# Direct sums by source for 60 of 125 columns, with the message in the weights

## The diff under test

Of 125 columns 60 are summed directly (before 20), and 65 scattered (before 105). The operands change places: the message, multiplied by a one-hot of the source's slot (8 slots of 16 features), is the 128x128 stationary operand, and a one-hot row over 13*128 = 1664 positions is the moving one, in four products of 416 columns (before four of 400). At the end the sums are transposed back. In sheaf three direct columns run in each of 20 group steps (before one in each of 20), in product five in each of 12 group steps (before one in each of 20). Some tiles move to inner scopes.

```diff
-DG = 4
+DG = 12
 DC = DG * GRP
 SG = NG - DG
 SC = SG * GRP
...
 class DirectSums:
-        self.oh_lo = [c.sb(f"{name}_ohl{b}", [P, P]) for b in range(2)]
-        self.oh_hi = [c.sb(f"{name}_ohh{b}", [P, NT]) for b in range(2)]
+        self.hot = [c.sb(f"{name}_hot{b}", [P, MJ * P]) for b in range(2)]
+        self.spot = [c.sb(f"{name}_spot{b}", [P, MR, D]) for b in range(2)]
+        self.count = c.sb(name + "_count", [P, MJ * P], F16)
...
     def products(self, pe, b, start):
         for q in range(self.BANKS):
-            mm = pe.matmul(self.acc[:, q, 0:self.w * D], self.oh_lo[b][:, :],
-                           self.wide[b][:, q * self.w:(q + 1) * self.w, :].rearrange("p t d -> p (t d)"),
-                           start=start, stop=True, skip_group_check=True)
+            mm = pe.matmul(self.acc[:, q, 0:self.w], self.spot[b][:, :, :].rearrange("p r f -> p (r f)"),
+                           self.hot[b][:, q * self.w:(q + 1) * self.w], start=start, stop=True,
+                           skip_group_check=True)
         mm.then_inc(self.added, 1)
...
+    def prepare(self, v, ch, i):
+        k = self.k
+        at = bass.ds(i * CH, DC)
+        ch(v.tensor_scalar(self.slot_i[:, :], k.src_i[:, at], 7, MR - 1, ALU.logical_shift_right, ALU.bitwise_and))
+        ch(v.tensor_copy(self.slot[:, :], self.slot_i[:, :]))
+        ch(v.tensor_tensor(self.slot_hot[:, :, :], bc(self.slot[:, :], [P, DC, MR], 2),
+                           bc(k.iota[:, 0:MR], [P, DC, MR], 1), ALU.is_equal))
+        ch(v.tensor_tensor(self.row[:, :], k.src_hi[:, at], self.slot[:, :], ALU.subtract))
+        ch(v.tensor_scalar(self.row[:, :], self.row[:, :], float(P // MR), None, ALU.mult))
+        ch(v.tensor_tensor(self.row[:, :], self.row[:, :], k.src_lo[:, at], ALU.add))
...
         v.wait_ge(self.added, m + 1)
-        v.tensor_tensor(self.oh_lo[b][:, :], k.iota[:, :], k.src_lo[:, at].to_broadcast([P, P]),
+        v.tensor_scalar(self.hot[b][:, :], self.count[:, :], self.row[:, at], None,
                         ALU.is_equal).then_inc(self.made, 1)
-        v.tensor_tensor(self.oh_hi[b][:, :], k.iota[:, 0:NT], k.src_hi[:, at].to_broadcast([P, NT]),
-                        ALU.is_equal).then_inc(self.hot, 1)
-        v.wait_ge(self.hot, m + 5)
-        v.tensor_tensor(self.wide[b][:, :, :], bc(self.oh_hi[b][:, :], [P, NT, D], 2),
-                        M[:, bass.ds(d, 1), 0:D].to_broadcast([P, NT, D]), ALU.mult).then_inc(self.made, 1)
+        shape = [P, MR, D]
+        v.tensor_tensor(self.spot[b][:, :, :],
+                        self.slot_hot[:, at, :].rearrange("p a r -> p (a r)").unsqueeze(2).to_broadcast(shape),
+                        M[:, at, 0:D].to_broadcast(shape), ALU.mult).then_inc(self.made, 1)
...
+ROUNDS, STEPS, PER_STEP = 5, 4, (3, 3, 3, 3)
+def direct_columns(m, n):
+    start = sum(PER_STEP[0:n])
+    return [(m * sum(PER_STEP) + d, d % 2) for d in range(start, start + PER_STEP[n])]
...
 # sheaf_edges, VectorE
-                        if half is not None:
-                            spread_column(q, half)
+                        for d, half in direct:
+                            sums.vector(v, M[1 - b], i - 1, d, half)
                         evacuate(q)
...
-                    with v.Fori(0, DC // 2 - 1) as m:
-                        ch.enter(m, 10)
-                        group_step(2 * m + 1, 1)
-                        group_step(2 * m + 2, 0)
-                        ch.leave(DC // 2 - 1, 10)
+                    with v.Fori(0, ROUNDS) as m:
+                        ch.enter(m, 5 * STEPS)
+                        for n in range(STEPS):
+                            group_step(STEPS * m + (n + 1), direct_columns(m, n) if direct_before else ())
+                        ch.leave(ROUNDS, 5 * STEPS)
...
 # sheaf_edges, TensorE
                         hidden_layer(i * NG + q)
                         transpose(i * NG + q + 1)
-                        if d is not None:
+                        for d, half in direct:
                             sums.tensor(pe, i - 1, d, half)
                         pe.wait_ge(copied, i * NG + q + 2)
                         vectors(i * NG + q)
...
 # product_edges, VectorE
-                    with v.Fori(0, DC // 2) as m:
-                        outer_products(2 * m + (DG + 1))
-                        sums.vector(v, k, M[b], i, 2 * m, 0)
-                        outer_products(2 * m + (DG + 2))
-                        sums.vector(v, k, M[b], i, 2 * m + 1, 1)
+                    with v.Fori(0, DG // 2) as m:
+                        for half in range(2):
+                            outer_products(2 * m + (DG + 1 + half))
+                            for d in range(half * GRP, (half + 1) * GRP):
+                                sums.vector(v, M[b], i, 2 * GRP * m + d, d % 2)
...
 # product_edges, TensorE
-                    with pe.Fori(0, DC // 2) as m:
+                    with pe.Fori(0, DG // 2) as m:
                         for half in range(2):
                             n = i * NG + 2 * m + (DG + 1 + half)
                             transpose(n)
-                            sums.tensor(pe, i, 2 * m + half, half)
+                            for d in range(half * GRP, (half + 1) * GRP):
+                                sums.tensor(pe, i, 2 * GRP * m + d, d % 2)
                             multiply(n)
```

More of the change, by code:

```diff
@@ L1251, with __init__, vector_first @@
     BANKS = 4
-    def __init__(self, c, name, wide):
-        self.wide = wide
-        self.oh_lo = [c.sb(f"{name}_ohl{b}", [P, P]) for b in range(2)]
-        self.oh_hi = [c.sb(f"{name}_ohh{b}", [P, NT]) for b in range(2)]
-        self.acc = c.ps(name + "_acc", [P, self.BANKS, 512])
[L1258 to L1262, removed]
+    def __init__(self, k, c, name, total):
+        self.k, self.total = k, total
+        self.hot = [c.sb(f"{name}_hot{b}", [P, MJ * P]) for b in range(2)]
+        self.spot = [c.sb(f"{name}_spot{b}", [P, MR, D]) for b in range(2)]
+        self.slot_hot = c.sb(name + "_slot_hot", [P, DC, MR])
+        self.row = c.sb(name + "_row", [P, DC])
+        self.slot = c.sb(name + "_slot", [P, DC])
+        self.slot_i = c.sb(name + "_slot_i", [P, DC], I32)
+        self.count = c.sb(name + "_count", [P, MJ * P], F16)
+        self.acc = c.ps(name + "_acc", [P, self.BANKS, 512])
+        self.cleared, self.made, self.added, self.moved, self.turned, self.out_sem = (
+            c.sem(name + s) for s in ("_cleared", "_made", "_added", "_moved", "_turned", "_outs"))
+        self.w = MJ * P // self.BANKS
+    def vector_first(self, v, ch):
+        k = self.k
+        for j in range(MJ):
+            ch(v.tensor_scalar(self.count[:, j * P:(j + 1) * P], k.iota[:, :], float(j * P), None, ALU.add))
         for b in range(2):
-            v.memset(self.wide[b][:, :, :], 0.0).then_inc(self.hot, 1)
-            v.memset(self.oh_lo[b][:, :], 0.0).then_inc(self.hot, 1)
-        v.wait_ge(self.hot, 4)
+            v.memset(self.hot[b][:, :], 0.0).then_inc(self.cleared, 1)
+            v.memset(self.spot[b][:, :, :], 0.0).then_inc(self.cleared, 1)
+        v.wait_ge(self.cleared, 4)
     def tensor_first(self, pe):
-        pe.wait_ge(self.hot, 4)
+        pe.wait_ge(self.cleared, 4)
         for b in range(2):
@@ L1278, in products @@
         mm.then_inc(self.added, 1)
-    def vector(self, v, k, M, i, d, b):
+    PREPARED = 6
+    def prepare(self, v, ch, i):
+        k = self.k
+        at = bass.ds(i * CH, DC)
[6 more added lines that the diff above has]
+        ch(v.tensor_tensor(self.row[:, :], self.row[:, :], k.src_lo[:, at], ALU.add))
@@ L1282, in vector @@
+    def vector(self, v, M, i, d, b):
         m = i * DC + d
-        at = bass.ds(i * CH + d, 1)
+        at = bass.ds(d, 1)
         v.wait_ge(self.added, m + 1)
-        v.tensor_tensor(self.oh_lo[b][:, :], k.iota[:, :], k.src_lo[:, at].to_broadcast([P, P]),
+        v.tensor_scalar(self.hot[b][:, :], self.count[:, :], self.row[:, at], None,
                         ALU.is_equal).then_inc(self.made, 1)
-        v.tensor_tensor(self.oh_hi[b][:, :], k.iota[:, 0:NT], k.src_hi[:, at].to_broadcast([P, NT]),
-                        ALU.is_equal).then_inc(self.hot, 1)
@@ L1299, in vector_last, with tensor_last @@
         for q in range(self.BANKS):
-            v.tensor_copy(out[:, q * self.w:(q + 1) * self.w, :],
-                          self.acc[:, q, 0:self.w * D].rearrange("p (t d) -> p t d", d=D)).then_inc(self.out_sem, 1)
+            v.tensor_copy(self.total[:, q * self.w:(q + 1) * self.w],
+                          self.acc[:, q, 0:self.w]).then_inc(self.moved, 1)
+        v.wait_ge(self.turned, 1)
+        for j in range(MJ):
+            n = min(MR, NT - j * MR)
+            v.tensor_copy(out[:, j * MR:j * MR + n, :].rearrange("p r f -> p (r f)"),
+                          self.acc[:, j // 4, (j % 4) * P:(j % 4) * P + n * D]).then_inc(self.out_sem, 1)
+    def tensor_last(self, pe):
+        pe.wait_ge(self.moved, self.BANKS)
```

(114 more changed lines are left out.)

## The program it belongs to

```python
# sheaf layer, for every edge: xs = x[src], xd = x[dst]
F_s = householder(reflection(xs, xd)); F_d = householder(reflection(xd, xs))
L_sd = -jnp.einsum('eki,ekj->eij', F_s, F_d)
msg_s = coef[:, None] * jnp.einsum('eij,ej->ei', L_sd, xd)
msg_d = coef[:, None] * jnp.einsum('eji,ej->ei', L_sd, xs)
out = x - jnp.zeros_like(x).at[src].add(msg_s) - jnp.zeros_like(x).at[dst].add(msg_d)
# product layer
m = jnp.einsum('ei,ej,ijh->eh', x_j, edge_attr_e3nn, W_msg_tp) * norm_msg_tp
m = jax.nn.silu(m)
agg = jax.ops.segment_sum(m @ W_msg_lin * norm_lin, row, num_segments=n_nodes)   # row = src
```

## Baseline

| | us |
|---|---|
| median of three executions | 32849.93 |
| the profiled execution, its own time | 32827.4 |
| its span | 32825.6 |
| GpSimd busy | 22525.8 (69%) |
| VectorE busy | 16304.9 (50%) |
| TensorE matmul busy | 13676.3 (42%) |
| first to last scatter of sheaf, start | 19325.4 to 27323.2 |
| first to last scatter of product, start | 28108.6 to 32164.0 |

### Its profile

The page is one execution under the profiler, slowest core; times in us unless marked ns, Lnnn a source line. Parts: engine busy times, 40 slices in busy tenths (PEclk is TensorE's granted clock), DMA queues, the critical chain, the costliest instruction groups (busy, mean ns, idle before and its releaser), DMA issues. The chain is left out here.

```text
span 32825.6 us, 271822 instructions
## 1 busy us (share of the span) xinstructions
PE 13676.3 (42%) x71326; PEld 10482.1 (32%) x71326; DVE 16304.9 (50%) x34865; ACT 2585.7 (8%) x3901; POOL 22525.8 (69%) x20450
## 2 busy tenths in 40 slices
PE   2111100211110277775777445353535451666663
PEld 1111100211110166664666423232323230444442
DVE  4444439344443677775777534344444443444442
ACT  0000000000000000000000001010101010333320
POOL 5777750477775288885888677777777774777772
PEclk5555555555555588886888756676666665777775
DMA  3111113111112311111111110100000002000001
GB/s 54 16 16 16 16 11 144 17 27 27 27 28 49 106 32 32 33 30 23 33 33 33 21 14 11 14 11 14 11 14 11 14 10 59 17 17 13 17 11 56
DMA packets 1088986, 932.93 MB, mean 28 GB/s; under 512 B 580668, under 2 KB 1031892, under 8 KB 1063892
## 3 DMA queue, kind: packets, MB, share of 16 engines
q1 hardware_dynamic: 440100, 695.25, 7.3%
q0 software_dynamic: 646368, 201.76, 7.1%
q10 hardware_dynamic: 1872, 28.29, 0.2%
HBM read 497.08 MB, written 426.83 MB: 28 GB/s over the span
## 5 line engine op out<-in xcount | busy, mean ns | idle before, releaser
L493 POOL DMA_INDIRECT se_G<-tab,se_stage x3125 | 3325.7, 1064 | 1038.6 <-issue 1018.4
L493 POOL DMA_INDIRECT g1g_G<-tab,g1g_stage x3125 | 3144.7, 1006 | 1037.6 <-issue 1018.5
L1100 POOL DMA_INDIRECT messages<-pe_M,pe_rstage x2625 | 3198.1, 1218 | 859.8 <-issue 791.5
L493 POOL DMA_INDIRECT g2g_G<-tab,g2g_stage x3125 | 2948.9, 944 | 1038.4 <-issue 1019.3
L1100 POOL DMA_INDIRECT messages<-se_M,se_rstage x2625 | 3053.6, 1163 | 874.1 <-issue 792.5
L493 POOL DMA_INDIRECT c1c_G<-tab,c1c_stage x2125 | 2774.0, 1305 | 659.0 <-issue 640.1
L493 POOL DMA_INDIRECT c2c_G<-tab16b,c2c_stage x2125 | 2748.7, 1293 | 659.0 <-issue 640.1
L1497 PE MATMUL se_pTV<-ident,se_pair 128*32 128x128 f32 x3125 | 544.7, 315 | 4236.9 <-DVE se_pair L1404 4236.5
L711 PE MATMUL g1gh_acc<-g1gh_oh_hi,g1gh_oh_lo 128*128 128x100 bf16 x6250 | 635.0, 284 | 3486.0 <-DVE g1gh_oh_hi L692 3486.0
L1011 PE MATMUL g2gh_pB<-ident_b,src_lo 128*128 128x128 bf16 x2625 | 665.5, 286 | 3255.2 <-DVE rank L1004 3207.9
L1214 PE MATMUL c2cm_acc<-c2cm_hot,c2cm_part 128*128 128x512 f32 x6500 | 1727.4, 427 | 393.3 <-DVE c2cm_hot L1205 393.3
(11 more groups left out here) (594 smaller groups left out, 33600.5 us busy)
## 6 DMA issues: line engine op xcount, KB each, us to landing
scans<-g1w_W SPq DMA_DIRECT2D x25, 3187.5 KB, 9.9
c1cm_row<-match SPq DMA_DIRECT2D x500, 128.0 KB, 3.1
c2cm_row<-match SPq DMA_DIRECT2D x500, 128.0 KB, 3.1
edges<-g2g_G SPq DMA_DIRECT2D x25, 2062.5 KB
g2w_G<-edges SPq DMA_DIRECT2D x25, 2062.5 KB, 11.6
scans<-g2w_W SPq DMA_DIRECT2D x25, 2062.5 KB, 7.3
g1g_G<-tab,g1g_stage POOLq DMA_INDIRECT x3125, 2.4
g2g_G<-tab,g2g_stage POOLq DMA_INDIRECT x3125
```

Source lines behind the costliest of these rows:

```text
L493: g.indirect_dma_start(out=G[b][:, t, :], out_offset=None, in_=table, in_offset=bass.IndirectOffsetOnAxis(ap=stage[b][:, t:t + 1], axis=0) ...
L1100: g.indirect_dma_start(out=view, in_=M[b][:, DC + t, :], in_offset=None, out_offset=bass.IndirectOffsetOnAxis(ap=stage[b][:, t:t + 1], axis=0)
```

## A guess before measuring

The prediction took the chain through VectorE and TensorE to bound sheaf and TensorE to bound product, no longer GpSimd's transfers. Sum: 32850 + 1650 (sheaf) + 2600 (product) - 400 (coming back) = 36700 us, range 35600 to 37800.

## On the chip

The edit cost 12.9% of the run time.

The changed kernel takes 37088.95 us (median of eight executions, 37026.84 to 37129.62) against 32842.4 us for the kernel before (eight, 32806.51 to 32854.29): ratio 1.129, 95% interval 1.1278 to 1.1302. It is 4247 us slower. The forecast was 36700 us with a range of 35600 to 37800.

The account below looks back on a forecast made before the run.

Parts of the forecast that it names:

- That GpSimd would stop being the bound in both stages: Sheaf and product: GpSimd falls to 272 and 101 us a chunk, below 391 and 267 us with the added TensorE work.
- The strongest way to the other side: Both stages: TensorE hides added columns in idle time, 2000 scatters of 1.5 us fall away, about 29500 us; faster 0.05.
- Product: 267 us for a chunk: Product stage: 178+50 us of TensorE work and some 40 us of waits, against 163 before; 2600 us more.
- Sheaf: a step of 14.5 us and 391 us for a chunk: Sheaf loop: three columns made in the same step add 8.6 us a step, 172 a chunk; some 1650 us more.
- What comes back: 400 us: Outside the two stages: about 150 us from shorter scans by source, 250 us guessed from ranking disturbing gathers less.

## Review

### Why the prediction was right

The main cause of the 13% is TensorE's fp32 work in the direct sums. A column costs it 2.85 us at the full clock, in the old form (four products of 400 columns) as in the new (four of 416), and 40 more of them in each chunk of both stages are put in the place of 40 scatters of 1.5 us on GpSimd. With the operands of these products in float32r (and the tiles cleared by another instruction once in each stage), the kernel takes 31950.8 us in one execution in place of 37089: 5140 us less, more than the whole loss. With 20 columns in the new form it takes 32447 us, ratio 0.9873 to the kernel before, so the form alone does not make the loss. With VectorE's compare cut to a thirteenth of its width, which leaves 12 of 13 blocks of the sums out, it still takes 36459 us, so VectorE's compares are a small part at most. A second cause adds to the first in sheaf: the order of the work, by which TensorE waits some 2 us in each step and then works at the lower clock. With the first column of a step made and multiplied earlier the kernel takes 35884 us, 1205 less.

Point by point:

- *That GpSimd would stop being the bound in both stages.* Right. It waits 3347 us for sheaf's messages and 4065 us for product's, and the saved scatters only lengthen those waits. In sheaf VectorE, which waited 2810 us for gathers before, now waits for one once, 147 us at the start. The strongest way to the other side, that TensorE would hide the added columns in idle time, fell with that. In product TensorE was idle for 55 us of a chunk's 163 before (2683 us busy in 4070), and 40 more columns need 40*2.85 = 114 us. In sheaf the chain through VectorE and TensorE filled 219 of a chunk's 332 us; 114 us on top of it make 333 us, an estimate that leaves no gain even without the wait and the lower clock.
- *Product: 267 us for a chunk,* as 178 us of direct columns, 50 us of TensorE's other work and 40 us of waits and the scan. Right: 6531/25 = 261 us. The steps with five columns take 15.58 us each without a gap on TensorE, the plain ones 5.1 us on average. The three terms measured 171, 63 and 27 us (TensorE busy 5867 us in the stage, 4287 of it in direct columns); the second and the third missed by 13 us each, one over and one under, so that part of the close sum is luck: +2430 us for +2600.
- *Sheaf: a step of 14.5 us and 391 us for a chunk.* The mechanism held, the step was mis-sized: 16.0 us. The forecast had the wait for the first one-hot row, but priced the columns at the full clock (2.96 us). They took 3.61 us on average, 5420.9 us in all against 4287.4 us for the same 1502 columns in product, since the granted clock is 0.50 at the head of the bursts of columns, as in the 3 us from 23029.06 us on. The part of a chunk outside these steps came out smaller than forecast, 410-20*16.0 = 90 us for 101, which hid a third of the miss: 410 us for 391, and +1990 us for +1650 with the last columns.
- *What comes back: 400 us.* Too much. The stages with the ranking and all else ahead of sheaf gave 92 us, for 250 guessed: the gathers of the two GCN passes went only from 1305 to 1286 ns and from 1293 to 1270 ns. The two scans and what follows them gave about 75 us, for 150. The three misses, +340, -170 and +235 us, come to about the 389 us by which the time stands above the forecast: two of them cancel in part.
- *Not seen:* how much of sheaf's loss is only order. Making the first of a step's three columns before the group's pair, and multiplying it before the transposes, with no work taken away, brings 1205 us back (35884 us; steps of 13.4 us on average). The old loop had hidden this: it multiplied in a step the column that VectorE had made a step earlier, and the new one makes and uses its columns in the same step.
- *Not seen:* that the new form is worth 1.3% where GpSimd is the bound. The forecast said that a column gets cheaper for VectorE, but not that GpSimd's scatters take 600 us less in all (1108 and 1045 ns each for 1218 and 1163) when the 128x1600 multiply is gone; with 20 columns in the new form the kernel takes 32447 us for 32860 before.

What stays open: what makes the clock fall in sheaf's steps. It falls behind an idle stretch of 2 us and, in most steps, behind one of 0.5 us with short work around it. The length of the gap alone does not decide it: with the first column made early, that column took 4.75 us in most steps and 3.06 us in others behind the same 0.5 us, and with the short compare three columns took 8.65 us in one step and 11.68 us in another behind 1.04 and 1.06 us. No run separated the gap from the work around it.

### What to carry to other kernels

Price moved work on the engine that receives it, for the whole loop, before counting what the bound engine saves: here 40 transfers of 1.5 us were bought with 40 columns of 2.85 us, and the new bound was above the old one. If products with a one-hot operand are the price, look at the format first: fp32 cost 2.85 us a column, float32r 0.99. And make what an engine needs first in a step before the step's other work, so that it does not wait; that order alone was worth 1205 us here.

### What the runs showed of the hardware

- A float32r product is recorded as one instruction, an fp32 one as two, and costs about a third: 0.99 us for 4x416 columns in product against 2.85 us. No run here shows why it is not one half.
- TensorE's clock drops inside a busy loop. In one step of sheaf it was 0.98 in the 5 us ahead of a burst of columns, 0.50 in the first 3 us of it and 1.00 after; in product, with no gap between steps, it was 1.00 through 13 us. In product's plain steps (TensorE waits 2.57 us for ScalarE in each) it stood at 0.50 throughout 50 us, and ten products of 16 columns took 2.31 us for 1.18. It was still 0.50 in the first 2.7 us of the columns right behind those steps, and these five columns took 16.10 us for 14.13. The Trainium skill, "TensorE: Matmul & The Clock Gate", section "What's actually happening", names two levels, 1.2 GHz when idle and 2.4 GHz when busy; the stretches at 0.50 and 1.00 agree with the levels.
- VectorE stretches GpSimd's indirect transfers. A scatter of 0.97 us took 2.50 us beside a 128x1600 multiply, and a gather of 0.94 us took 1.56 us beside a 128x1664 compare:

```profile
23032.93 0.94 POOL L493 DMA_INDIRECT se_G<-tab,se_stage  x1 [0.30 <-issue]
23033.83 1.09 DVE L1308 TENSOR_SCALAR sed_hot<-sed_count,sed_row 128x1664 f32<-128x1664 f16 x1 [3.62 <-PE sed_acc L1284]
23034.18 1.56 POOL L493 DMA_INDIRECT se_G<-tab,se_stage  x1 [0.30 <-issue]
```

  With the compare cut to 128 positions sheaf's gathers took 949 ns on average for 1070, and product's scatters 972 for 1247. The Trainium skill, "SBUF — State Buffer", section "Who interferes with whom", says that VectorE, in the modes in which one instruction uses two ports, contends with GpSimd for a shared pair of ports, and that whoever issues first gets the pair for the whole instruction while the other is fully blocked. The compare's rows agree: the gather began 0.35 us into a compare of 1.09 us, 0.74 us before its end, and took 0.62 us longer than the one before it.
